# Message stage of a graph layer: two early record loads made to wait for gathers

### Which function is being tuned?

```python
# 1250 nodes of 512 words, 40000 edges sorted by destination
xs = x[:, :C] @ (W_in2f_s / np.sqrt(C))
xv = jnp.einsum('nci,cf->nfi', x[:, C:].reshape(n, C, 3), W_in2f_v) / np.sqrt(C)
sj = xs[idx_j]                          # node rows, gathered by the edge's source
vj = xv[idx_j]
...
W = (h @ Wf2 + bf2) * rcut_ij[:, None]  # filters of each edge
m_s = s2 * W[:, :2 * F]
m_v = (v2.reshape(e, 2 * F, 3) * W[:, 2 * F:4 * F, None]).reshape(e, 6 * F)
...
agg = jax.ops.segment_sum(x_ij, idx_i, num_segments=n)   # sums by destination
...
x = x + gnn(layernorm(x)) + mix(layernorm(x))
x = x + ffn(layernorm(x))               # 8 experts, 2 of them for each node
```

### What was edited?

SyncE's record loads of groups 2 and 3 wait, before they are issued, for the semaphore that the gathers of groups 0 and 1 raise when they have landed. As SyncE works in order, all later record loads come after them. Nothing else changes.

```diff
         LATE_RECORDS, LATE_GATHERS, LATE_ONEHOTS = 4, 4, 2
+        HELD_RECORDS = (2, 3)
...
                     sp.wait_ge(b_ready, q - RBS + 1)
+                if q in HELD_RECORDS:
+                    sp.wait_ge(gathered[(q - 2) % GBS], gathers(q - 2))
                 if q == LATE_RECORDS:
                     sp.wait_ge(y_psum, NB)
```

### What did one profiled run look like?

One profiled execution on the slowest core, in us unless ns is written; L12 is line 12 of the kernel. 1 busy time (PEld: TensorE's weight loads), 2 busy tenths in 40 slices (PEclk: granted clock), 3 DMA queues, 4 the chain that ended last, 5 costly groups with the idle time before them and its releaser, 6 DMA issues.

```text
span 1269.5 us, 16249 instructions
## 1 busy us (share of the span) xinstructions
PE 1190.8 (94%) x4108; PEld 700.0 (55%) x4108; DVE 1071.0 (84%) x1998; ACT 812.4 (64%) x1822; POOL 870.8 (69%) x795
## 2 busy tenths in 40 slices
PE   4999999989999999899999999999999999977995
PEld 3566666767766664344444444444444444766882
DVE  5958999899989995699999999999999997589325
ACT  3667777777767660576776767767767674775330
POOL 6357777777777775688888888888888881053650
PEclk8989999999999999899999999999999999987996
DMA  9248876887799966988888898988898881554557
GB/s 276 63 153 298 296 266 256 314 304 270 291 320 358 305 236 233 351 302 309 316 309 307 305 315 305 311 309 302 315 309 304 310 265 34 203 188 143 183 172 235
DMA packets 106608, 337.65 MB, mean 266 GB/s; under 512 B 16783, under 2 KB 17803, under 8 KB 100373
## 3 DMA queue, kind: packets, MB, share of 16 engines
q0 software_dynamic: 57264, 188.75, 41.5%
q1 hardware_dynamic: 49252, 147.88, 35.4%
HBM read 211.27 MB, written 125.30 MB: 265 GB/s over the span
## 4 chain that ended last, share of the span: by engine, by line
PE 76%; DVE 12%; DMA 4%; issue 3%; ACT 2%; POOL 1%; SPq 0%; DVEq 0%; POOLq 0%; ACTq 0%
PE PS L2306 22%; PE PS L2311 22%; PE PS L2242 11%; PE PS L2431 6%; DVE RR L1587 4%; PE PS L2109 3%; PE PS L2119 2%; PE PS L2087 2%; DMA X<-in_x 1%; DMA edge_records<-RR 1%; DVE h_low L1580 1%; PE PS L2240 1%; PE PS L2409 1%; POOL edge_records L953 1%; PE PS L2202 1%
## 5 line engine op out<-in xcount | busy, mean ns | idle before, releaser
L990 POOL DMA_INDIRECT RR<-node_table,RR x322 | 445.4, 1383 | 112.2 <-issue 64.0
L1250 ACT ACTIVATE RR<-RR 128x256 f32<-128x256 f32 x966 | 394.5, 494 | 194.1 <-PE PS L2311 155.6
L953 POOL DMA_INDIRECT edge_records<-RR x316 | 315.0, 997 | 107.3 <-issue 72.7
L2306 PE MATMUL PS<-RR 128*125 128x512 f32 x644 | 291.6, 595 | 3.8 <-DVE RR L1765 3.7
L2311 PE MATMUL PS<-RR 128*125 128x512 f32 x644 | 289.6, 592 | 0.0
L2306 PEld LDWEIGHTS PS<-RR 128*125 128x125 f32 x644 | 121.0, 189 | 162.1 <-issue 144.4
L2311 PEld LDWEIGHTS PS<-RR 128*125 128x125 f32 x644 | 120.9, 188 | 155.5 <-issue 155.5
L1587 DVE TENSOR_TENSOR RR<-PS,RR 128x512 f32<-128x512 f32 x237 | 161.0, 687 | 23.4 <-PE PS L2242 22.7
L2242 PE MATMUL PS<-wf_high,h_high 128*128 128x512 f32 x316 | 148.5, 470 | 8.7 <-DVE RR L1587 8.4
L1765 DVE TENSOR_TENSOR RR<-RR 128x1536 f32<-128x1536 f32 (+1 forms) x81 | 141.0, 1741 | 0.0
L2242 PE MATMUL PS<-wf_low,h_high 128*128 128x512 f32 x316 | 125.9, 398 | 0.0
(11 more groups left out here) (354 smaller groups left out, 1799.1 us busy)
## 6 DMA issues: line engine op xcount, KB each, us to landing
RR<-edge_records SPq DMA_DIRECT2D x48, 1040.0 KB, 6.6
expert_inputs<-RR SPq DMA_DIRECT2D x8, 2313.0 KB, 17.7
RR<-edge_records SPq DMA_DIRECT2D x27, 520.0 KB, 5.1
RR<-edge_records SPq DMA_DIRECT2D x15, 780.0 KB, 5.5
RR<-in_L_ffn_beta_w SPq DMA_DIRECT2D x8, 1024.0 KB
expert_w_raw<-in_L_ffn_expert_w SPq DMA_DIRECT2D x8, 1024.0 KB, 7.0
RR<-edge_records SPq DMA_DIRECT2D x31, 260.0 KB, 5.2
edge_records<-RR POOLq DMA_INDIRECT x322, 4.3
```

What stands on the lines that cost most here:

```text
L953: g.indirect_dma_start(out=rec_dram, out_offset=place, in_=ST[:, j, :], in_offset=None).then_inc(scattered[c], 16)
L990: g.indirect_dma_start(out=GB[q % GBS][:, t, 1:5, :].rearrange("p k n -> p (k n)"), out_offset=None, in_=tab_dram, in_offset=bass.Indirect ...
L1250: last = a.activation(message_slot(q)[:, t, k:k + 5:4, :], GB[q % GBS][:, t, 0:k + 3:k + 2, :], ACT.Copy, scale=record_slot(q)[:, t, 4 * C ...
L2306: te.matmul(PS[0:NT, 2 * (r % PSS), :], OH[q % OHS][:, t, 0:NT], GB[q % GBS][:, t, 1:5, :].rearrange("p k n -> p (k n)"), start=(n == 0), ...
```

### How fast was the old version?

| | |
|---|---|
| median of 3 runs | 1273.63 us (1270.42 to 1277.26) |
| span of the profiled execution | 1269.5 us |
| TensorE (PE) busy | 1190.8 us, 94% |
| VectorE (DVE) busy | 1071.0 us, 84% |
| ScalarE (ACT) busy | 812.4 us, 64% |
| GpSimd (POOL) busy | 870.8 us, 69% |
| chain that ended last | PE 76%, DVE 12%, DMA 4% |
| DMA over the span | 265 GB/s |

### Faster or slower?

About level: a run takes 0.44% more time than it did.

| | before | after |
|---|---|---|
| median of 15 runs | 1273.36 us (1268.67 to 1277.26) | 1278.45 us (1276.81 to 1281.81) |
| ratio, 95% interval | | 1.0044 [1.0034, 1.0054] |
| span of the profiled execution | 1269.5 us | 1278.0 us |
| last scatter of the first stage begins | 493.73 us | 496.17 us |
| from that scatter to the start of the sums of group 3 | 48.1 us | 55.5 us |

The changed kernel takes 5.1 us more by the medians, and 5.6 us by the ratio, which is not the quotient of the medians. The two profiled executions differ by 8.5 us: 2.4 us of that arose before the last scatter, where the two programs are the same, 7.4 us between it and the sums of group 3, and behind the last sums the second took 1.1 us less, by chance as far as is known. So in what follows, times in a trace are counted from the start of its last scatter ("+26.8 us").

What follows compares the result with a forecast made beforehand. TensorE's sums, gapless from 541.82 us, were taken to set the end, so only the start of group 3's sums counts. 3.3 us delay less 1.3 absorbed gives 2 us later: 1275.5 us, range 1270.5 to 1280.5.

Steps and rivals of the forecast that it cites:

- within 0.5%: Whole kernel: time within 0.5% of before, chance 0.82; the middle forecast was 2 us later, 0.15%.
- the chance of 0.12 for more: Whole kernel: chance of 0.12 that it is slower than the within 0.5% case; faster had 0.06.
- the first gathers would land sooner: Two 1,040 KB record loads leave the first gathers' side; VectorE can read them at an estimated 507.5 us, before at 511.42.
- the mixing would end sooner: Last mixing matmuls on TensorE start about 2.5 us sooner, at full clock; the earlier end becomes idle time.
- The load of group 2: Group 2's records: asked for at about 508.5 us, land some 6 us later at 514.5 (median 6.6).
- the landing of group 2's gathers: Four gathers end issue at 518.5 us, land at about 524 by the 5.4 us median and some contention; before, read at 520.49.
- strongest way to a slower end: Late gathers of groups 2 and 3 each miss by 3 us more in full DMA queues, TensorE stays at low clock: 1282 us.
- 3.3 us of delay: Delay from group 2's late read, ahead of group 1's sums on TensorE: start about 528 us instead of 524.85.
- the wait of 1.31 us ahead of the sums of group 3: TensorE's former wait for VectorE there absorbs 1.3 us of the delay, as group 4's records no longer come last.
- the sums of group 1 run at the low clock again: TensorE: these sums start after a longer idle time, so again at the low clock; no size given.

### Why was the prediction right, and too low?

- That the kernel would be a little slower, within 0.5%, was right: 1.0044 [1.0034, 1.0054], 1278.45 against 1273.36 us, inside the range of 1270.5 to 1280.5 us. The middle, 1275.5 us, was 3 us low: 2 us of loss were forecast and 5.1 came. "Within 0.5%" was a near thing, as the interval goes beyond it; the chance of 0.12 for more was fair.
- The main cause of the loss: the node rows of group 2 reach VectorE 7.7 us later after the last scatter (34.5 in place of 26.8 us). The sums of group 1 stand behind that read in VectorE's order, so they start at 38.9 in place of 31.1 us, and TensorE stands idle for 7.04 us ahead of them in place of 2.42. Two things make the read late: since the record load of group 2 waits for a gather, the last gather of group 2 is issued 4.7 us later, and it then lands up to 4.0 us more slowly, beside the loads of groups 3, 4 and 5. The experiment that bears it out is the hold of group 2's load alone, which took 1.0040 [1.0027, 1.0052] of the time before, with the same late read; with the two loads held only until group 1's records had landed, the read came 4 us late and the time was 1.0005 [0.9992, 1.0019]. That the DMA queues moved 1.3 MB less at the start (260 GB/s in place of 340 over 16 us) goes with it; that this costs time by itself is not shown.
- That the first gathers would land sooner was right and well sized: their read was forecast at 13.8 us after the last scatter (507.5 us) and came at 13.2. So was it right that the mixing would end sooner and that this would turn into idle time: it ended 4.5 us sooner after the last scatter, and 4.98 us of idle time followed. Moving VectorE's reads to get the same earlier end with no load held gave 1.0009 [1.0000, 1.0019].
- The load of group 2 was sized well: landed 20.8 us after the last scatter by the forecast, 20.6 in the trace.
- The term that was mis-sized is the landing of group 2's gathers. The forecast named the kernel's median of 5.4 us "and some contention", but its sum (issued by 518.5, landed at 524) leaves 0.1 us for contention. The four took up to 8.9 us, and up to 9.8 us in a second trace, against at most 4.9 us before, since the loads of groups 3, 4 and 5 (1,040 KB each when of four tiles) ran beside them. The read was thus forecast at 30.3 us after the last scatter (524 us) and came at 34.5: 3.5 us of that is the landing, 0.7 us the later issue. That is about the 3 us by which the time was off, in one trace. When group 4's load was held back from them too, the four landed in at most 6.2 us. The forecast had this as its strongest way to a slower end, 3 us more for the gathers of groups 2 and 3 each and 1282 us; for group 2 it came true.
- The forecast's sum was 3.3 us of delay less the wait of 1.31 us ahead of the sums of group 3. Its own rows give 3.5 us for the read (524 against 520.49) and 3.2 for the sums behind it. The wait of 1.31 us did go, but that slack was of one execution: in a second trace of the same kernel before there was none there and 3.22 us ahead of the sums of group 2 instead, and the stretch from the last scatter to the sums of group 3 took 50.8 us in place of 48.1. Against the mean of two traces each (49.5 and 55.9 us) the delay is 6.4 us, and the median times differ by 5.1.
- The forecast had the sums of group 1 run at the low clock again, as before, and gave that no price. The clock fell further (0.66 of full speed in 24 us in place of 0.86), and these sums took 10.0 us in place of 8.8. With TensorE kept busy by filling matmuls they took 7.1 us and the time stayed at 1.0044 [1.0028, 1.0059]: not the main cause. A share of under 2 us is not ruled out.
- Open: the shares of the late issue and of the crowding, and with them what holding group 3's load alone costs. That hold delays neither the load nor the first gather of group 2, and cost 1.0037 [1.0022, 1.0052]; the last gather of group 2 took 9.1 us. Its read and the start of the sums of group 1 came no later than with the shorter hold of both loads, which cost nothing that can be measured; but those sums ran at a granted clock of 0.58 in place of 1.00 at first, which is 2.1 us of the 4.1 us between the two. And as either load held alone costs nearly the whole loss, the two holds don't add up. Taking group 5's load out of the way as well had group 2 read 2 to 3 us sooner and gave no time back (1.0061 [1.0046, 1.0077]).

### What carries over to other kernels?

Where the queues fill up some microseconds later, a transfer held back for a smaller, more urgent one can be paid for twice: what depends on it starts later (4.7 us here), and its bytes and those of the loads behind it then meet the next urgent ones (up to 4.0 us more). Size the landing of a gather by the queue's load at that moment in the changed order (4.9 us at most before, 8.9 after, for the same four gathers), not by the kernel's median (5.4 us), and follow the gain to the engine that ends last: here the 4.5 us won on the mixing became idle time whole. Before reading a few microseconds out of one trace, take a second one of the same program: the 50 us from the last scatter to the sums of group 3 differed by 2.7 us between two.

### What did the runs show that was not expected?

- Either hold alone costs nearly what both do: 1.0040 and 1.0037 against 1.0044 and 1.0042.
- Less traffic beside the early gathers hastened group 0 by 4.5 us and group 1 not at all (read 21.7 us after the last scatter against 21.4), as group 2's load goes out in the middle of group 1's gathers. With group 3's load alone held, where group 2's had gone out ahead of them, group 1 was read at 19.2 us.
- Filling TensorE's idle time, so that the sums of group 1 ran at the full clock, gave nothing that can be measured in either kernel (1.0011 [0.9993, 1.0028] on the one before, 1.0044 [1.0028, 1.0059] on the one after). In the kernel before, the next sums waited 2.08 us for data instead; in the changed one they waited 0.31 us.
